# First expert index sooner, fewer skew bytes: a start and a layout reordered in a fused attention and expert-lookup layer

### Which function is being tuned?

```python
# x: (4, 4096, 1024) f32, 16 attention heads of 64, window 256
def attn(x):                                   # x is layer-normed
    q, k, v = split_heads(x @ w_qkv.T)
    qE = einsum('bhld,rd->bhlr', q, rel_emb)   # 129 relative positions
    rel = take_along_axis(qE, clip(j - i, -64, 64) + 64)
    scores = (q @ k.T + rel) / 8
    scores = where((j > i) | (i - j >= 256), -inf, scores)
    return (softmax(scores) @ v) @ w_out.T
def ffn(x):                                    # x is layer-normed, then rms-normed to xn
    q = (xn @ w_q.T).reshape(b, t, 8, 2, 128)
    s1, i1 = top_k(q[..., 0, :] @ keys[:, :, 0].T, 8)    # of 256
    s2, i2 = top_k(q[..., 1, :] @ keys[:, :, 1].T, 8)
    fs, pk = top_k(s1[..., :, None] + s2[..., None, :], 8)  # of 64
    fi = take_along_axis(i1 * 256 + i2, pk)              # 64 experts for each row
    hidden = gelu(einsum(xn, expert_down[fi])) * relu(fs)
    return einsum(hidden, expert_up[fi])                 # tables of 65536 x 1024 f32
x = x + attn(layernorm(x)); x = x + ffn(layernorm(x))
```

### What does the change do?

- PE starts on the identity matrix alone; mask, iota and normw have semaphores and waits of their own, and normw is loaded behind the first skew.
- The plan puts the six value projections of the first tiles behind score heads 0 to 4; `av`, not the first score, waits for them.
- In every tile the queries of the selection are projected, transposed and matched by quarters (`fq`, `ft`, `sim`), and in the first tile head 0 is selected ahead of the second quarter. Up to six units (`EARLY`) are then put into the first tile.
- The host lays out the weights so that each partition's run is contiguous, and DMAs move it in pieces of 2048 f32 (8 KB).
- The skew has the 16 heads innermost: rows of 128 x 16, 65 x 16 of them written from `stg`, the zeros written once. It comes back in two halves of 64 partitions; each half's rows begin at its own diagonal, so the bias is added by three matmuls, with an identity matrix masked to the upper or lower half, instead of two, and reads `skr` with a stride of 16 elements.
- `eq` and `scb` have memory of their own instead of a part of `skr`.

```diff
-SKW = 192
+SKW = 128
+EARLY = 6
 # first_steps: v's removed; tile_steps:
-        for j, t in enumerate((2, 0, 1)):
-            a += [("v", t, 0, f"A{2 * j % 4}"), ("v", t, 1, f"A{(2 * j + 1) % 4}")]
+        late_v = {0: [(2, 0), (2, 1)], 1: [(0, 0)], 2: [(0, 1)], 3: [(1, 0)], 4: [(1, 1)]} if t == 2 else {}
             a.append((2, "sc", h, f"A{(h + 1) % 3}"))
+            for tv, half in late_v.get(h, []):
+                a.append((4, "v", (tv, half), "A3"))
-              (3, "tn", 0, "T0"), (4, "fq", 0, "A2"), (4, "fq", 1, "A3"), (4, "fq", 2, "A0"),
-              (3, "ft", 0, "T1"), (4, "fq", 3, "A1")]
...
+              (3, "tn", 0, "T0")]
+        rest = ["fq0", "ft0", "sim0", "fq1", "ft1", "sim1", "fq2", "sim2", "sim3", "ft2", "fq3", "sim4",
+                "ft3", "sim5", "sim6", "sim7"]
...
+            for i2, (h0, nh) in enumerate(sel_parts(t - 2)):
+                if kind == "sim" and i == h0 + nh - 1:
+                    a.append((3 + nh / 2, "sel", i2, None))
...
+            if t == 2 and nu < EARLY and (nu or (kind == "sel" and i == 1)):
+                unit()
 # sp:
+        e.wait_ge(s_stgz, 1)
+        e.dma_start(out=skd.rearrange("(i w) -> i w", w=SKROW)[:, 65 * NH:SKROW],
+                    in_=skr[:, 0:63 * NH]).then_inc(s_skz, 16)
...
-                e.dma_start(out=skd.rearrange("(i w) -> i w", w=SKROW), in_=stg[:, :]).then_inc(s_skw, 16)
+                e.dma_start(out=skd.rearrange("(i w) -> i w", w=SKROW)[:, 0:65 * NH], in_=stg[:, :]
+                            ).then_inc(s_skw, 16)
...
-                e.dma_start(out=skr[:, :],
-                            in_=bass.AP(skd.tensor, 0, [[SKROW - 1, 128], [1, SKROW]])).then_inc(s_skr, 16)
+                for half in range(2):
+                    e.dma_start(out=skr[64 * half:64 * (half + 1), :],
+                                in_=bass.AP(skd.tensor, 64 * half * SKROW, [[SKROW - NH, 64], [1, SKROW]])
+                                ).then_inc(s_skr, 16)
 # gps:
+        def load(w, src, s):
+            e.dma_start(out=w.rearrange("p (a o) -> p a o", o=2048),
+                        in_=src.rearrange("p (a o) -> p a o", o=2048)).then_inc(s, 16)
 # pe:
-        e.wait_ge(s_const, 64)
+        e.wait_ge(s_ident, 16)
...
-                adds += [(128 * mid + 64, skr[:, SKW * i:SKW * i + 64]),
-                         (128 * cur, skr[:, SKW * i + 64:SKW * i + 192])]
+                bias = skr.rearrange("p (c h) -> p c h", h=NH)[:, :, i]
+                adds += [(128 * mid + 64, ident3[:, 128:256], bias[:, 0:64]),
+                         (128 * cur, ident3[:, 128:256], bias[:, 64:128]),
+                         (128 * cur, ident3[:, 256:384], bias)]
...
-                free_after("fq", t, 2 * i)
-                free_after("fq", t, 2 * i + 1)
-                transposes(st, nat[:, 1024 * i:1024 * (i + 1)])
+                free_after("fq", t, i)
+                take(st)
+                for c in range(4):
+                    o = 512 * i + 128 * c
+                    m = e.transpose(out=PS[st.bank][:, 128 * c:128 * (c + 1)], in_=nat[:, o:o + 128],
+                                    identity=identb)
+                m.then_inc(s_full[st.bank], 1)
```

More of the change, by code:

```diff
@@ L99, in tile_steps @@
               (3, "ln2", 0, None),
-              (3, "tn", 0, "T0"), (4, "fq", 0, "A2"), (4, "fq", 1, "A3"), (4, "fq", 2, "A0"),
-              (3, "ft", 0, "T1"), (4, "fq", 3, "A1")]
[L102 to L108, removed]
+              (3, "tn", 0, "T0")]
+        rest = ["fq0", "ft0", "sim0", "fq1", "ft1", "sim1", "fq2", "sim2", "sim3", "ft2", "fq3", "sim4",
+                "ft3", "sim5", "sim6", "sim7"]
+        weights = {"fq": 4, "ft": 1.5, "sim": 2.5}
+        nb = 2
+        for x in rest:
+            kind, i = x[:-1], int(x[-1])
+            if kind == "ft":
+                a.append((weights[kind], kind, i, f"T{(i + 1) % 2}"))
+                continue
+            a.append((weights[kind], kind, i, f"A{nb % 4}"))
+            nb += 1
+            for i2, (h0, nh) in enumerate(sel_parts(t - 2)):
+                if kind == "sim" and i == h0 + nh - 1:
+                    a.append((3 + nh / 2, "sel", i2, None))
         return a
@@ L142, in make_plan @@
                 unit()
-            put(kind, t, i, bank)
+            if kind == "v" and t == 2:
+                put(kind, i[0], i[1], bank)
+            else:
+                put(kind, t, i, bank)
             w += wt
+            if t == 2 and nu < EARLY and (nu or (kind == "sel" and i == 1)):
+                unit()
         while k >= 0 and nu < 64 * (k + 1):
@@ L160, in build_core_program @@
     xh = nc.dram_tensor("xh", [NT * 128, D], F32, kind="ExternalInput").ap()
[L161 to L164, removed]
+    wqkvd = nc.dram_tensor("wqkvd", [3, 128, 8 * D], F32, kind="ExternalInput").ap()
+    woutd = nc.dram_tensor("woutd", [128, 8 * D], F32, kind="ExternalInput").ap()
+    wqd = nc.dram_tensor("wqd", [2, 128, 8 * D], F32, kind="ExternalInput").ap()
+    keysd = nc.dram_tensor("keysd", [128, 16 * NKEYS], F32, kind="ExternalInput").ap()
     relTd = nc.dram_tensor("relTd", [128, 65], F32, kind="ExternalInput").ap()
     normwd = nc.dram_tensor("normwd", [128, D], F32, kind="ExternalInput").ap()
-    identd = nc.dram_tensor("identd", [128, 128], BF16, kind="ExternalInput").ap()
+    identd = nc.dram_tensor("identd", [128, 3 * 128], BF16, kind="ExternalInput").ap()
     iotad = nc.dram_tensor("iotad", [128, 8], BF16, kind="ExternalInput").ap()
@@ L183, in sem @@
         return ctx.enter_context(nc.semaphore(name))
-    wqkv = sb("wqkv", [128, 8 * 3072], BF16)
+    wqkv = [sb(f"wqkv{i}", [128, 8 * 1024], BF16) for i in range(3)]
     wout = sb("wout", [128, 8 * 1024], BF16)
-    wq = sb("wq", [128, 8 * 2048], BF16)
+    wq = [sb(f"wq{i}", [128, 8 * 1024], BF16) for i in range(2)]
     keys = sb("keys", [128, 16 * 256], BF16)
     normw = sb("normw", [128, D], F32)
-    identb = sb("identb", [128, 128], BF16)
+    ident3 = sb("ident3", [128, 3 * 128], BF16)
     iota8 = sb("iota8", [128, 8], BF16)
@@ L205, in build_core_program @@
     r1 = sb("r1", [128, 2560], BF16)
-    stg = sb("stg", [128, SKROW], BF16)
+    stg = sb("stg", [128, 65 * NH], BF16)
     skr = sb("skr", [128, SKROW], BF16)
+    eq = sb("eq", [128, 512], BF16)
+    scb = sb("scb", [128, 256], F32)
     expb = sb("expb", [128, 4 * 384], BF16)
@@ L295, in sp @@
         e.dma_start(out=xtile(2), in_=xh[256:384, :]).then_inc(s_x[2], 16)
-        e.dma_start(out=identb[:, :], in_=identd).then_inc(s_const, 16)
+        e.dma_start(out=ident3[:, :], in_=identd).then_inc(s_ident, 16)
         e.dma_start(out=relf[:, :], in_=relTd).then_inc(s_relf, 16)
@@ L299, in sp @@
             e.dma_start(out=xtile(t), in_=xh[128 * t:128 * (t + 1), :]).then_inc(s_x[t], 16)
-        e.dma_start(out=maskb[:, :], in_=maskd).then_inc(s_const, 16)
-        e.dma_start(out=iota8[:, :], in_=iotad).then_inc(s_const, 16)
-        e.dma_start(out=normw[:, :], in_=normwd).then_inc(s_const, 16)
+        e.wait_ge(s_stgz, 1)
+        e.dma_start(out=skd.rearrange("(i w) -> i w", w=SKROW)[:, 65 * NH:SKROW],
+                    in_=skr[:, 0:63 * NH]).then_inc(s_skz, 16)
+        e.dma_start(out=maskb[:, :], in_=maskd).then_inc(s_mask, 16)
+        e.dma_start(out=iota8[:, :], in_=iotad).then_inc(s_iota, 16)
         for st in plan:
@@ L325, in sp @@
                     e.wait_ge(s_fi, parts_before(n))
-                e.dma_start(out=skr[:, :],
-                            in_=bass.AP(skd.tensor, 0, [[SKROW - 1, 128], [1, SKROW]])).then_inc(s_skr, 16)
+                for half in range(2):
+                    e.dma_start(out=skr[64 * half:64 * (half + 1), :],
+                                in_=bass.AP(skd.tensor, 64 * half * SKROW, [[SKROW - NH, 64], [1, SKROW]])
+                                ).then_inc(s_skr, 16)
+                if n == 0:
+                    e.dma_start(out=normw[:, :], in_=normwd).then_inc(s_normw, 16)
             elif st.kind == "out":
@@ L346, in gps @@
     def gps(e):
[L347 to L360, removed]
+        def load(w, src, s):
+            e.dma_start(out=w.rearrange("p (a o) -> p a o", o=2048),
+                        in_=src.rearrange("p (a o) -> p a o", o=2048)).then_inc(s, 16)
+        for i, s in enumerate((s_wqq, s_wk, s_wv)):
+            load(wqkv[i], wqkvd[i], s)
+        load(wout, woutd, s_wout)
+        load(wq[0], wqd[0], s_wq[0])
+        load(keys, keysd, s_keys)
+        load(wq[1], wqd[1], s_wq[1])
         for u in range(NU):
@@ L388, in transposes, with project @@
                 m = e.transpose(out=PS[st.bank][:, 128 * c:128 * (c + 1)],
-                                in_=src[:, 128 * c:128 * (c + 1)], identity=identb[:, :])
+                                in_=src[:, 128 * c:128 * (c + 1)], identity=identb)
             m.then_inc(s_full[st.bank], 1)
-        def project(st, x, w, width, o):
+        def project(st, x, w, o):
             take(st)
@@ L435, in pe @@
                 if n:
```

(81 more changed lines are left out.)

21 lines of the change are left out of this document (10 added, 11 removed).

### What does the profiler show before the change?

The page is one execution under the profiler, slowest core; times in us unless marked ns, Lnnn a source line. Parts: engine busy times, 40 slices in busy tenths (PEclk is TensorE's granted clock), DMA queues, the critical chain, the costliest instruction groups (busy, mean ns, idle before and its releaser), DMA issues.

```text
span 3457.6 us, 30987 instructions; the slowest of 8 cores (3442.8 to 3457.6 us)
## 1 busy us (share of the span) xinstructions
PE 1632.9 (47%) x7920; PEld 707.3 (20%) x7920; DVE 2103.7 (61%) x5191; ACT 762.4 (22%) x1239; POOL 1171.9 (34%) x1035
## 2 busy tenths in 40 slices
PE   6453554535445454544545445444544545445223
PEld 3221221212122121221212212121221212212000
DVE  2557575675756757565675756757565675756644
ACT  3231321313123131221313113131221313113000
POOL 0133333333333333333333333334333333333332
PEclk8666766767666666766666667666776667667555
DMA  9699999999999999999999999999999999999999
GB/s 181 104 178 169 184 169 183 169 169 183 169 181 169 173 178 169 182 169 183 169 169 182 169 183 169 171 180 169 183 170 180 170 172 181 169 180 170 173 169 158
DMA packets 166300, 596.30 MB, mean 172 GB/s; under 512 B 18032, under 2 KB 20208, under 8 KB 166128
## 3 DMA queue, kind: packets, MB, share of 16 engines
q0 software_dynamic: 155760, 550.57, 98.0%
q1 hardware_dynamic: 10368, 43.75, 3.6%
HBM read 1123.78 MB, written 20.97 MB: 331 GB/s over the span
## 4 chain that ended last, share of the span: by engine, by line
DMA 53%; PE 17%; issue 13%; DVE 12%; ACT 3%; POOL 1%; DVEq 0%; SPq 0%; POOLq 0%; ACTq 0%; another core or an unknown queue 0%
DMA ring<-expt,fi 52%; PE psA L395 7%; PE psU L544 6%; DVE ring L783 3%; DVE diagb L794 2%; POOL ring L369 1%; PE psT L388 1%; ACT tb L572 1%; DVE ti L726 1%; PE psT L479 1%; DVE tv L721 1%; DMA normw<-normwd 1%; PE psA L469 1%; DVE pk L746 1%; ACT L564 1%
## 5 line engine op out<-in xcount | busy, mean ns | idle before, releaser
L783 DVE SCALAR_TENSOR_TENSOR ring<-ring,xnb 128x1024 bf16<-128x1024 bf16 x1024 | 1247.3, 1223 | 1130.1 <-DMA ring<-expt,fi 1128.1
L369 POOL DMA_INDIRECT ring<-expt,fi x1024 | 1165.1, 1138 | 2247.2 <-PE psU L544 1981.5
L544 PE MATMUL psU<-ring,diagb 128*128 128x512 bf16 x2048 | 829.9, 526 | 1169.7 <-DVE diagb L794 1125.2
L544 PEld LDWEIGHTS psU<-ring,diagb 128*128 128x128 bf16 x2048 | 217.8, 121 | 1448.5 <-issue 1395.9
L637 ACT ACTIVATE hg<-hd 128x4 f32<-128x4 f32 (+1 forms) x259 | 53.2, 205 | 1693.3 <-DVE ring L783 1681.0
L794 DVE TENSOR_SCALAR diagb<-identb,hg,wall 128x128 bf16<-128x128 bf16 x1024 | 252.1, 318 | 4.2 <-ACT hg L637 4.2
L395 PE MATMUL psA<-wqkv,tb 128*128 128x512 bf16 x768 | 221.3, 442 | 13.6 <-ACT tb L572 9.8
L612 ACT ACTIVATE expb<-psA,nmax 128x384 bf16<-128x384 f32 x256 | 141.2, 579 | 262.1 <-DVE nmax L696 236.2
L456 PE MATMUL psA<-kring,r 64*128 64x384 bf16 x256 | 111.9, 437 | 123.4 <-ACT expb L612 119.4
L388 PE MATMUL psT<-identb,nat 128*128 128x128 bf16 x768 | 71.8, 249 | 199.3 <-DVE nat L687 136.9
L696 DVE TENSOR_REDUCE nmax<-psA 128x1 f32<-128x384 f32 x256 | 135.5, 551 | 43.0 <-PE psA L469 42.7
(11 more groups left out here) (76 smaller groups left out, 1470.3 us busy)
## 6 DMA issues: line engine op xcount, KB each, us to landing
ring<-expt,fi POOLq DMA_INDIRECT x1024
skd<-stg SPq DMA_DIRECT2D x16, 768.0 KB
skr<-skd SPq DMA_DIRECT2D x16, 768.0 KB, 11.1
xb<-xh SPq DMA_DIRECT2D x18, 512.0 KB, 15.0
out<-xb SPq DMA_DIRECT2D x15, 512.0 KB
wqkv<-wqkvT POOLq DMA_DIRECT2D x3, 2048.0 KB, 35.7
wq<-wqT POOLq DMA_DIRECT2D x2, 2048.0 KB, 78.0
wout<-woutT POOLq DMA_DIRECT2D x1, 2048.0 KB, 67.3
```

The costliest lines, as they stand in the source:

```text
L369: e.indirect_dma_start(out=slot(u), out_offset=None, in_=expt[:, :], in_offset=IndirectOffsetOnAxis(ap=fi32[:, c:c + 1], axis=0),).then_in ...
L544: m = e.matmul(psU[:, 512 * half:512 * (half + 1)], diagb[:, d:d + 128], slot(i)[:, 1024 + 512 * half:1024 + 512 * (half + 1)], start=(s = ...
L783: e.scalar_tensor_tensor(out=dn, in0=dn, scalar=1.0, in1=xnb[:, D * (k % 2):D * (k % 2 + 1)], op0=AO.mult, op1=AO.mult, accum_out=hd[:, c: ...
```

### What were the times without the change?

| what | value |
|---|---|
| median of 3 runs | 3460.32 us (3458.08 to 3465.07) |
| profiled execution's own time | 3459.18 us |
| span of its slowest core (core 5); all cores | 3457.6 us; 3442.8 to 3457.6 us |
| busy: DVE, PE, POOL, ACT | 61%, 47%, 34%, 22% |
| share of DMA queue 0 (weights and gathers), 1 (the rest) | 98.0%, 3.6% |
| bytes written by DMA; granted TensorE clock | 596.30 MB; 0.677 |

### What happened to the run time?

Run time went up by 1.0%.

The changed kernel took 3497.06 us (median of 4 runs, 3492.05 to 3499.99), and the kernel before, run beside it, 3462.27 us. The ratio is 1.0101, with a 95% interval from 1.0085 to 1.0117: about 35 us slower, where 49 us faster was forecast (3411 us from 3460).

The account below looks back on a forecast made before the run. The prediction took the transfer of gathered expert rows as the bound, with DMA engines always busy at 174 GB/s from 320 to 3400 us. It summed 3460 - 24 - 25 = 3411 us, 8 times in 10 between 3388 and 3436.

Parts of the forecast that it names:

- the start: Before the first gathers: DMA idles about 32 us because the first gather is issued only at 125.52 us; 24 us counted as gain.
- the middle: In each tile's skew DMAs: bytes halved, worth 31 us by proportion, but partly hidden already; 25 us counted as gain.
- the weight loads: Loading of the weights at the beginning: the 8 KB runs move the same bytes, so nothing was counted.
- the six early dots: In the first tile: dotting six experts early makes ring slots come free sooner; no size of its own.
- Starting PE on the identity alone: Ahead of the first gather: PE no longer spends 20.09 us waiting for all constants; no separate gain was given.
- The value projections behind the scores: Ahead of the first gather: value matmuls go behind the first scores, helping the index be ready near 100 us.
- one quarter of the selection's queries before head 0: Ahead of the first gather: head 0 needs one query quarter, without 24 matmuls of three others (7.94 us) ahead of it.
- The slower scores: In the scores: the extra matmul per head and strided bias fall on a PE 47% busy; no cost was counted.
- The way to a slower time that the prediction named: In every tile: strided bias and split transposes lengthen scores, slots free late, DMA idles some 5 us; 3490 us.

### Why was the prediction wrong?

The forecast was 3411 us, 24 us from the start and 25 us from the middle. The time was 3497 us: the start lost about 62 us and the middle gained about 27, by the first accumulation on PE, which came at 220.3 us instead of 158.1. By runs on another chip three parts make up the 62: 42 us for the weight loads (177.9 us with the old ones put back), 13 for the six early dots (165.2 us without them too), and 7 for what is left. Without the weight loads the forecast would still have missed: the ratio was then 0.9965, which is 3450 us on this chip, outside the range from 3388 to 3436. So two terms failed, the weight loads at nothing and the 24 us of the start.

- **The main cause: the weight loads, counted as nothing because they "move the same bytes".** This step failed. The contiguous host layout turned packets of 2.05 KB as written into packets of 14.9 KB (mean), each of which kept its engine for 1.6 us instead of 0.23, and while they ran (to about 95 us) the other queue's small transfers crawled: 0.68 MB in the first 20 us instead of 1.93, the first x tile at 21.5 us instead of 6.1, 30 us for a skew write of 260 KB. With the new weight loads alone the kernel before went from 3489.32 to 3543.77 us (ratio 1.0152); with the old ones put back the changed kernel had a ratio of 0.9965 instead of 1.0101, so they cost it about 47 us. With the same layout loaded by DMAs of a quarter run each, packets of 3.7 KB, the ratio was 0.9971: the size is the cause, not the layout. The Trainium skill, in "DMA: Bandwidth & Descriptors", section "Queues, rings and completion order", states that each DMA engine goes round-robin between its queues and switches only at packet boundaries. By that rule a longer packet on one queue is a longer wait for each packet of the other, and the traces agree (x at 6.6, 12.5 and 21.5 us for 2.05, 3.7 and 14.9 KB).
- **Starting PE on the identity alone was to take away a wait of 20 us.** It took it away and gained nothing, even with the weight loads of before: the next wait, for the query weights, ends at 25.98 us, and the skew is written at 38.6 us instead of 39.0. A wait for constants until 24.45 us hid a wait for weights until about 26. The prediction read the wait that ended last and not the one just behind it.
- **The value projections behind the scores, and one quarter of the selection's queries before head 0.** The forecast had the first index near 100 us. The value projections remained ahead of the first selection on PE, whose order is fixed, so moving them gained nothing that is shown: the scores of the first tile could begin at 58 us instead of 68, but with the values among them they ended at 90.1. Matching one quarter of the queries before head 0 did gain: from the last of the score matmuls to the first gather it took 33.6 us instead of 37.5, 4 us of the 25 that the forecast needed.
- **The slower scores were dismissed because PE is 47% busy.** That holds for the middle, but in the first tile PE is the path. The bias matmuls take 1002 ns per head instead of 500, which cost 4.5 us over the 16 heads at full clock (18.7 us instead of 14.2). With the new skew alone in the kernel before, the clock fell to 1.2 GHz in that stage as well (24.8 to 25.7 us), and the first gather was 11 us late; in the changed kernel it stayed at 0.87 to 0.96. So with the old weights and without the early dots the scores ended 7 us later than before (90.1 us instead of 82.7), the quarters gave 4 back, and the first gather came at 123.8 us, 4 us later than before and not 25 sooner. The Trainium skill, in "SBUF — State Buffer", in the note on cachelines in the section "Door 1: The DMA port swizzle", says that SBUF reads go at full rate only with at least two hits per 16-byte line; the bias is read at a stride of 16 bf16, 32 bytes. The trace agrees: at the same shapes, reading the strided operand took 412 instead of 265 ns (128 columns) and 295 instead of 235 ns (64).
- **The six early dots were to free slots sooner.** By the traces they delay the first accumulation from 165.2 to 177.9 us: they take DVE in the middle of the selection, and the plan frees the first slot only behind the eighth dot. In the traces the 129th gather is still 12 us later with them. In the measured time a loss is not shown (ratio 0.9956 without, 0.9965 with, intervals overlapping).
- **The middle came out near its forecast.** 25 us were forecast from halving the skew's bytes. The skew alone gave a ratio of 0.9946, 19 us of net gain after a start 13 us slower, so 32 us behind the start. In all six runs that have the new skew this figure is between 23 and 32 us, and in the one without it it is 2 us. By the pace of the gathers alone (872 of them in 2803.2 us instead of 2822.9, on the same chip) it is 20 us, or 23 over all of them. That fewer bytes are the reason is argued from the DMA engines, busy all the time in both kernels; the new skew also gives two temporaries memory of their own, and the two were not tested apart.
- The way to a slower time that the prediction named (DMA idle some 5 us in every tile) did not come: DMA is busy 1.03 from 320 to 3400 us after as before. The kernel is slower by another way, in its first 220 us.

### What carries over to other kernels?

When a bulk load is made contiguous, look in the profile at the bytes per packet of its queue, and ask which small transfers on another queue wait beside it; if the first compute needs them, cut the load into DMAs that cannot merge. Before a wait is counted as gained, find the next wait that ends behind it. In a kernel bound by its stream of gathers, bytes taken off the other queue were worth 20 to 32 us here, where their share of the DMA time gave 31, and start-up work counts engine by engine, whatever the mean load says.

### What did the runs show of the hardware?

- Two dims that are contiguous on both sides were moved as one: a load written as four pieces of 4 KB per partition (as written) ran in packets of 16384 bytes, and the same pieces as separate DMAs in packets of 4096 bytes (means with the 4-byte packets among them: 14.9 and 3.7 KB).
- Large packets made the weights arrive only a little sooner: the software queue moved 2.39 MB instead of 1.66 in the first 20 us, the three QKV loads landed after 33.0 us instead of 35.7 (medians), and the last weights were in at 94.5 us instead of 104.8 (medians of the cores). The loads on the other queue took three times as long or more (with the new weights alone, x 33.2 us instead of 10.7 and normw 79.5 instead of 20.1).
- A matmul that reads its moving operand at a stride of 32 bytes took 412 ns instead of 265 for 128 columns.
- The same stage of the same core was granted 2.4 GHz in one kernel and 1.2 GHz in another, with projections ahead of it in both: from 70 to 80 us PE was 9.36 us busy at clock 1.00 before, and 10.00 us busy at 0.50 with the new skew alone. Cores of one execution differ too: the same 16 score heads of the kernel before took 14.2 us on six cores at 1.00 and 18.6 us on one at 0.63.
